# A vision-transformer layer on one core: an earlier store of the table, and small work moved from VectorE to ScalarE

### Which function is being tuned?

```python
h = layernorm(patches(x) @ w_tok + b_tok) * gamma + beta
a = layernorm_no_affine(h)                       # eps 1e-5
h = h + attention(a)                             # q, k l2-normalised over tokens; w_qkv, w_attn, b_attn
f = layernorm_no_affine(h)
scores = relu(f.mean(axis=1) @ w1.T) @ w2.T      # (64, 3072)
mask = one at the 768 largest of softmax(scores), else zero
hid = relu((f @ w_mfc.T) * mask)
out = h + hid @ w_ffn.T
```

### What does the change do?

- SP issues the store of a chunk two steps sooner (`m - TAB_FROM - 2` for `m - TAB_FROM - 4`), in the step in which DVE's step before has finished that chunk.
- The copy of an image's scale and shift (`keep_ln`, 98x4) moves from DVE to ACT, to the end of its step.
- In the search, ACT forms the lower bound and the two trials from the count of trials kept; DVE only makes the verdict (`verdict`, for `narrow`). DVE's count of the first trial moves from the end of a step to the middle of the next one in the first loop.
- In the second loop ACT counts both trials, and DVE none.
- In the first loop PE sums the counts after `project`, not before it.

```diff
-                if 0 <= m - TAB_FROM - 4 < CHUNKS:
-                    store_tab(m - TAB_FROM - 4)
+                if 0 <= m - TAB_FROM - 2 < CHUNKS:
+                    store_tab(m - TAB_FROM - 2)
                 if 0 <= m - TAB_FROM < CHUNKS:
                     load_tab(m - TAB_FROM)
...
+            def keep_ln(m, c):
+
+                act.wait_ge(ln_ready, c)
+                nc.scalar.activation(ffn_ln[0:HALF, m, :, :], ln[0:HALF, 2, :, :], ACT.Copy).then_inc(ffn_ln_kept, 1)
...
+            def next_trials(g, r):
+                starts = 1 if r < HIGH_ROUNDS else 2
+                turn = turn_of(r)
+                passed = g * (ROUNDS - 2) + r - starts
+
+                if turn > FIRST_TURN[starts - 1]:
+                    act.wait_ge(kept_ready, g * ROUNDS + r)
+                    nc.scalar.activation(bound[:, :], steps_up[:, :], ACT.Identity, bias=bound[:, :],
+                                         scale=sizes[turn - 1]).then_inc(bound_ready, 1)
+                    act.wait_ge(bound_ready, passed + 1)
+                else:
+                    act.wait_ge(search_ready, 2 * g + starts)
+                nc.scalar.activation(trials[:, :], offsets[:, turn, :], ACT.Identity, bias=bound[:, :],
+                                     scale=1.0).then_inc(trial_ready, 1)
+
             def count_signs(g, r):
 
-                act.wait_ge(trial_ready, g * (ROUNDS + 2) + r + (1 if r < HIGH_ROUNDS else 2))
-                nc.scalar.activation(signs, key, ACT.Sign, bias=trials[:, 1:2], scale=-1.0,
+                act.wait_ge(trial_ready, g * ROUNDS + r + 1)
+                if g == 1:
+                    nc.scalar.activation(signs[0], key, ACT.Sign, bias=trials[:, 0:1], scale=-1.0,
+                                         accum_out=counts[:, 0:1])
+                nc.scalar.activation(signs[1], key, ACT.Sign, bias=trials[:, 1:2], scale=-1.0,
                                      accum_out=counts[:, 1:2]).then_inc(count_act, 1)
...
             def choose(g, k):
                 if 4 <= k < 4 + HIGH_ROUNDS:
+                    next_trials(g, k - 4)
                     count_signs(g, k - 4)
...
                     normalise_h1(n - 3, n)
+                if on(8):
+                    keep_ln(n - 8, n)
...
-            def keep_ln(m, c):
-
-                dve.wait_ge(ln_ready, c)
-                nc.vector.tensor_copy(ffn_ln[0:HALF, m, :, :], ln[0:HALF, 2, :, :]).then_inc(ffn_ln_kept, 1)
...
-            def narrow(g, r):
-                starts = 1 if r < HIGH_ROUNDS else 2
-                turn = r + LOW_ROUNDS - HIGH_ROUNDS if r < HIGH_ROUNDS else r - HIGH_ROUNDS
-                rounds = g * ROUNDS + r
-
-                dve.wait_ge(bound_ready, g * (ROUNDS + 2) + r + starts)
-                nc.vector.tensor_scalar(
-                    next_trials[:, :], offsets[:, turn + 1, :],
-                    bound[:, :], None, ALU.add).then_inc(next_ready, 1)
-                dve.wait_ge(total_done, rounds + 1)
+            def verdict(g, r):
+
+                dve.wait_ge(total_done, g * ROUNDS + r + 1)
                 nc.vector.scalar_tensor_tensor(out=kept[:, :], in0=cross(0, TRIALS), scalar=1.0,
                                                in1=limits[:, :], op0=ALU.mult, op1=ALU.is_lt,
                                                accum_out=steps_up[:, :]).then_inc(kept_ready, 1)
-                dve.wait_ge(kept_ready, rounds + 1)
-                dve.wait_ge(next_ready, rounds + 1)
-                size = step_size[:, turn:turn + 1]
-                nc.vector.scalar_tensor_tensor(out=trials[:, :], in0=size.to_broadcast([P, TRIALS]),
-                                               scalar=steps_up[:, :], in1=next_trials[:, :], op0=ALU.mult,
-                                               op1=ALU.add).then_inc(trial_ready, 1)
-                nc.vector.scalar_tensor_tensor(out=bound[:, :], in0=size, scalar=steps_up[:, :], in1=bound[:, :],
-                                               op0=ALU.mult, op1=ALU.add).then_inc(bound_ready, 1)
+
+            def last_bound(g, r, out):
+                dve.wait_ge(kept_ready, g * ROUNDS + r + 1)
+                dve.wait_ge(count_act, g * ROUNDS + r + 1)
+                then(nc.vector.scalar_tensor_tensor(out=out, in0=steps_up[:, :], scalar=1.0, in1=bound[:, :],
+                                                    op0=ALU.mult, op1=ALU.add))
...
+            def choose_count(g, k):
+                if 5 <= k < 5 + HIGH_ROUNDS:
+                    count_below(g, k - 5)
+                if 6 + HIGH_ROUNDS <= k < 6 + ROUNDS:
+                    count_below(g, k - 6)
...
                     aggregate(n, [k for k, lag in ((2, 8), (1, 3), (0, 1)) if on(lag)], collected(n))
+                choose_count(0, n - SELECT_FROM)
                 if on(6):
                     attention_products(n - 6, p)
...
-                if on(8):
-                    keep_ln(n - 8, n)
                 choose(0, n - SELECT_FROM)
...
             def total(g, r):
 
-                pe.wait_ge(count_ready, g * ROUNDS + r + 1)
+                if g == 0:
+                    pe.wait_ge(count_ready, r + 1)
                 pe.wait_ge(count_act, g * ROUNDS + r + 1)
...
-                choose(0, n - SELECT_FROM)
                 if on(7):
                     project(n - 7, (n - 7) % 2)
+                choose(0, n - SELECT_FROM)
```

More of the change, by code:

```diff
@@ L113, in vit_tower @@
         unread = [below.bitcast(U16)[:, t * FQ:(t + 1) * FQ] for t in range(2)]
-        signs = tied.bitcast(F16)[:, 0:FQ]
+        signs = [tied.bitcast(F16)[:, t * FQ:(t + 1) * FQ] for t in range(2)]
         lo_T = sb("lo_T", [P, NG, B], I32)
@@ L193, in vit_tower @@
         others = sb("others", [P, 1])
-        offsets = sb("offsets", [P, LOW_ROUNDS + 1, TRIALS])
-        step_size = sb("step_size", [P, LOW_ROUNDS])
+        offsets = sb("offsets", [P, LOW_ROUNDS, TRIALS])
         limits = sb("limits", [P, TRIALS])
-        first_limits = sb("first_limits", [P, TRIALS])
-        weights = sb("weights", [P, TRIALS])
+        first_limits = sb("first_limits", [P, GROUPS, TRIALS])
+        weights = sb("weights", [P, GROUPS, TRIALS])
         trials = sb("trials", [P, TRIALS])
-        next_trials = sb("next_trials", [P, TRIALS])
         kept = sb("kept", [P, TRIALS])
@@ L312, in vit_tower @@
         bound_ready = sem("bound_ready")
-        next_ready = sem("next_ready")
+        search_ready = sem("search_ready")
         wtok_h_ready = sem("wtok_h_ready")
@@ L385, in sel_span, with turn_of @@
             return ps[rows, CROSS, SEL_AT:SEL_AT + SPAN]
+        sizes = [float((TRIALS + 1) ** (LOW_ROUNDS - 1 - r)) for r in range(LOW_ROUNDS)]
+        FIRST_TURN = LOW_ROUNDS - HIGH_ROUNDS, 0
+        def turn_of(r):
+            return r + FIRST_TURN[0] if r < HIGH_ROUNDS else r - HIGH_ROUNDS
         def members(g):
@@ L517, in _ @@
             for r in range(LOW_ROUNDS):
-                size = float((TRIALS + 1) ** (LOW_ROUNDS - 1 - r))
-                pool.memset(step_size[:, r:r + 1], size)
                 for t in range(TRIALS):
-                    pool.memset(offsets[:, r, t:t + 1], (t + 1) * size - 0.5)
-            pool.memset(offsets[:, LOW_ROUNDS, :], 0.0)
+                    pool.memset(offsets[:, r, t:t + 1], (t + 1) * sizes[r] - 0.5)
             pool.memset(ones, 1.0)
@@ L712, in sum_exponents @@
                 act.wait_ge(count_act, g * ROUNDS + HIGH_ROUNDS)
-                nc.scalar.activation(signs, dist, ACT.Exp, scale=1.0, accum_out=exp_sum[:, :]).then_inc(exp_sum_ready, 1)
+                nc.scalar.activation(signs[0], dist, ACT.Exp, scale=1.0, accum_out=exp_sum[:, :]).then_inc(exp_sum_ready, 1)
             def log_of_sum(g):
@@ L726, in choose @@
                 if 5 + HIGH_ROUNDS <= k < 5 + ROUNDS:
+                    next_trials(g, k - 5)
                     count_signs(g, k - 5)
@@ L817, in _ @@
             nc.vector.memset(squares[:, :, :], 1.0)
[L819 to L822, removed]
+            for t, below_count, sign_sum in ((first_limits, K - 0.5, 2 * K - F - 0.5), (weights, 1.0, 2.0)):
+                nc.vector.memset(t[:, 0, 0:1], below_count)
+                nc.vector.memset(t[:, 0, 1:2], sign_sum)
+                last = nc.vector.memset(t[:, 1, :], sign_sum)
+            last.then_inc(fills_set, 1)
             def collect(k, m, source, ready):
@@ L990, in distances, with start_search @@
                 then(nc.vector.tensor_scalar(key, dist_bits[:, :, 1], 2 ** 15 - 1, None, ALU.bitwise_and))
[L991 to L995, removed]
+                then(nc.vector.tensor_copy(limits[:, :], first_limits[:, g, :]))
+            def start_search():
+                nc.vector.memset(bound[:, :], 0.0).then_inc(search_ready, 1)
             def count_below(g, r):
-                dve.wait_ge(trial_ready, g * (ROUNDS + 2) + r + (1 if r < HIGH_ROUNDS else 2))
+                dve.wait_ge(trial_ready, g * ROUNDS + r + 1)
```

(42 more changed lines are left out.)

### What does the profiler show before the change?

The page is one execution under the profiler, slowest core; times in us unless marked ns, Lnnn a source line. Parts: engine busy times, 40 slices in busy tenths (PEclk is TensorE's granted clock), DMA queues, the critical chain, the costliest instruction groups (busy, mean ns, idle before and its releaser), DMA issues. The chain is left out here.

```text
span 1527.6 us, 35772 instructions
## 1 busy us (share of the span) xinstructions
PE 1187.6 (78%) x12724; PEld 1099.1 (72%) x12724; DVE 1098.1 (72%) x3301; ACT 775.0 (51%) x2304; POOL 783.2 (51%) x899
## 2 busy tenths in 40 slices
PE   0746565676665689888778788589899899999998
PEld 0635464565564688777667677489889899999998
DVE  1625555444444688898888898689899988878784
ACT  2533333333333466665676665155665455555555
POOL 3713333333222465554544441377677777777774
PEclk9977767757767798999998997599999999999999
DMA  7953333333333366655444400356555566666664
GB/s 158 211 127 96 98 90 90 88 96 99 99 97 100 92 165 157 157 142 133 127 122 121 123 22 21 94 171 182 159 171 172 151 182 185 189 191 188 182 187 120
DMA packets 180038, 204.55 MB, mean 134 GB/s; under 512 B 25931, under 2 KB 161334, under 8 KB 179862
## 3 DMA queue, kind: packets, MB, share of 16 engines
q1 hardware_dynamic: 148118, 117.10, 30.3%
q0 software_dynamic: 24576, 75.52, 17.0%
q10 hardware_dynamic: 7168, 9.64, 2.1%
HBM read 168.56 MB, written 23.99 MB: 126 GB/s over the span
## 5 line engine op out<-in xcount | busy, mean ns | idle before, releaser
L602 POOL DMA_INDIRECT arena<-ffn_table,index x384 | 401.5, 1046 | 151.8 <-issue 103.3
L564 POOL TENSOR_TENSOR sqsk<-sums 128x2 f32<-128x2 f32 x64 | 12.7, 198 | 437.5 <-ACT act_junk L671 437.5
L1272 PE MATMUL ps<-wtok_h,split 128*98 128x192 f16 x768 | 214.5, 279 | 0.0
L1271 PE MATMUL ps<-wtok_l,split 128*98 128x192 f16 x768 | 214.1, 279 | 0.0
L1270 PE MATMUL ps<-wtok_h,split 128*98 128x192 f16 x768 | 213.3, 278 | 0.0
L1290 PE MATMUL ps<-hnT_h,wq_ah 128*128 128x196 f16 (+1 forms) x320 | 93.1, 291 | 148.9 <-ACT k L677 144.8
L1520 PE MATMUL ps<-arena,work 128*98 128x192 f16 x768 | 190.7, 248 | 11.5 <-DVE work L1210 11.0
L787 ACT ACTIVATE work<-ps 128x392 f16<-128x392 f32 x192 | 95.4, 497 | 198.9 <-PE ps L1296 189.3
L1522 PE MATMUL ps<-arena,work 128*98 128x192 f16 x768 | 190.4, 248 | 0.0
L1521 PE MATMUL ps<-arena,work 128*98 128x192 f16 x768 | 190.4, 248 | 0.0
L1290 PEld LDWEIGHTS ps<-hnT_h,wq_ah 128*128 128x128 f16 (+1 forms) x320 | 35.0, 109 | 187.8 <-issue 180.3
(11 more groups left out here) (230 smaller groups left out, 4186.5 us busy)
## 6 DMA issues: line engine op xcount, KB each, us to landing
landing<-in_x_dram SPq DMA_DIRECT2D x258, 196.0 KB, 4.0
work<-in_x_dram SPq DMA_DIRECT2D x126, 196.0 KB, 4.0
split<-split SPq DMA_DIRECT2D x192, 49.0 KB, 1.9
stream<-fresh ACTq DMA_DIRECT2D x64, 147.0 KB
h<-stream SPq DMA_DIRECT2D x64, 147.0 KB
out_dram<-fresh SPq DMA_DIRECT2D x64, 147.0 KB
arena<-ffn_table,index POOLq DMA_INDIRECT x384
ffn_table<-tab_rows SPq DMA_DIRECT2D x24, 192.0 KB, 4.1
```

The lines of the kernel that those rows point to most:

```text
L602: pool.indirect_dma_start(gathered[g][:, s, :], None, table, bass.IndirectOffsetOnAxis(index[m % 2][:, s:s + 1], 0)).then_inc(rows_in[g], 16)
L1271: nc.tensor.matmul(o, x_h[:, u, j // 2, half, j % 2], wtok_l[:, j, :], start=False, stop=False)
L1272: last = nc.tensor.matmul(o, x_l[:, u, j // 2, half, j % 2], wtok_h[:, j, :], start=False, stop=(j == JM - 1))
```

### What were the times without the change?

| | before |
|---|---|
| time, median of 3 | 1528.44 us (1526.8 to 1533.01) |
| profiled execution | 1529.38 us, span 1527.6 us |
| PE busy | 1187.6 us, 78% |
| DVE busy | 1098.1 us, 72% |
| ACT busy | 775.0 us, 51% |
| POOL busy | 783.2 us, 51% |
| mean granted clock of PE | 0.879 of full speed |

### Faster or slower?

Change in run time: -12.3%.

| | before | after |
|---|---|---|
| time, median of 3 | 1528.44 us | 1341.4 us (1340.61 to 1342.16) |
| ratio | | 0.877 (95% interval 0.874 to 0.880) |
| profiled execution, span | 1529.38 us, 1527.6 us | 1341.4 us, 1339.6 us |
| mean granted clock of PE | 0.879 | 0.939 |

A forecast was written before the change was run, and what follows sets the result against it. The prediction held that no engine is full in the table's stage and ACT's wait for an older chunk's store sets the step. Its sum was 1528 - 175 (table) - 25 (search) - 5 (second loop) = 1323 us, range 1280 to 1360.

The forecast's parts named there:

- The forecast's danger: Table's stage: ACT's 2.0 us a step wait for DVE's scale and shift grows by all the store's wait gives back.
- the second loop is held mostly by PE: Second loop: PE mostly sets its time, so the change gains only 5 us there.
- its rival: ACT's wait for DVE grows, ACT's added work (73 x 0.3 us, 40 rounds of about 1 us) shows: 1590 us; slower 0.02.
- the first terms: Table's stage, 175 us off as the store's wait goes; search, 25 us off at 1.3 us over 20 rounds.
- The main term: Table's stage: without ACT's wait for the late store, steps fall from 19.4 to 11.0 us; 175 of 184 us counted.

### Why was the prediction right about the gain and wrong about the second loop?

**The main cause: a buffer that came free too late.** Of the 188 us of span that the change gained, 184 came from the table's stage. ACT had waited 183.8 us in all for a chunk's store to land before it could write the buffer again. With the store issued two steps sooner and nothing else changed, the time fell from 1531.1 to 1345.5 us and that wait to nothing; with the store left late and four buffers in place of two it fell to 1344.6 us. The prediction subtracted the wait from the step, 19.4 - 8.4 = 11.0 us, and checked it against steps of 10.9 us without a table; the step came out at 11.4. It took 175 us and left 9 for ACT's new copy; the stage gave 184, and the rest of the change costs 2 us there (263.1 us for 261.1 with the store's step alone). The rest of the change as a whole is worth 2 us of span: 31 gained in the search of the first loop, 30 lost in the second loop.

**What stood behind the wait.** The forecast's danger was that ACT's wait for DVE's scale and shift would grow in its place. Just after the change it is the longest wait of the stage (total us, times, longest us; 120 to 300 us):

```profile
ACT hn L627 <- DVE ln L879: 72.8, 15, 4.9
```

That is 4.9 us a step, but before the change it was just as long (100 to 480 us):

```profile
ACT hn L625 <- DVE ln L849: 92.1, 19, 4.9
```

At 92.1/19 = 4.8 us a step it was already there, beside the store's wait and not hidden under it, and it didn't grow. More than half of it is a stall, which the change leaves alone: the DVE instruction that ACT waits for, 98x6 elements with two operands in SBUF, stands behind POOL's subtraction and ends within 0.03 us of it. Its group from 120 to 300 us after the change (busy us, mean ns):

```profile
L879 DVE SCALAR_TENSOR_TENSOR ln<-mv,ln 98x6 f32<-98x6 f32 x16 | 46.7, 2916 | 0.6
```

Where the subtraction isn't under way it takes 0.17 to 0.29 us.

**The copy of scale and shift.** The prediction took the copy's 2.1 us on DVE for a stall behind POOL's long subtraction, which might pass to the next instruction, and so credited nothing outside the search. In the steps between the table and the search it was so: 182.5 us became 178.8, and the next product on DVE went from 422 to 1667 ns a time. On ACT the copy takes 189 ns. In the search of the first loop the prediction took 25 us, 1.3 a round, a size for which it gave no working; the trace gave 31, and most steps of the search went from 11.7 us to between 9.3 and 9.5. With the copy put back on DVE, ahead of the verdict on the trials, that stretch grew by 34.8 us, from 249.4 to 284.2; so the copy's leaving explains the whole gain. The prediction also gave a share to the three small DVE operations that became two on ACT; with the copy back on DVE, their move and the new places of DVE's count and PE's sum together cost 3.5 us (284.2 us for 280.7 with the store's step alone). The stall still lasts until POOL's subtraction ends, but now comes behind the verdict and not ahead of it, so the next round's trials no longer wait for it.

**The step that failed: "the second loop is held mostly by PE".** The prediction gave that loop 5 us of gain; it took 30.4 us more. ACT's added work, put ahead of copies for which PE waits, made it longer. The prediction named no wait of the loop's search steps; the page before shows PE mostly 9 tenths busy there, and a busy share doesn't tell what ends last in a step. It counted the work added to ACT, about 1 us a round, in its rival alone, where another wait had to grow first. PE's longest waits in these steps, before (1000 to 1180 us) and after (808 to 990 us):

```profile
PE ps L1492 <- ACT work L779: 15.2, 20, 1.4
```
```profile
PE ps L1506 <- ACT work L808: 39.1, 17, 3.3
```

PE waited 0.8 us a step for ACT's copies of the transposed rows already before, and 2.3 us after. The step is a ring: PE's product, ACT's rectification and copy of the tokens, ACT's part of the search, ACT's copies of the rows, PE's transposes and next product. The ring without the search took 7.7 us in both kernels; ACT's part of the search in it went from 0.94 to 2.50 us (a second count of 0.93, bound and trials of 0.65), and 20 rounds of 1.56 us make 31 us. ACT had room elsewhere in the step: it waits 2.5 us there for PE. With the same work put behind ACT's copies, and PE's sum of the counts behind its product, the loop took 542.0 us and the kernel 1304.8; the two moves aren't told apart. With one of the two counts put back on DVE the loop took 572.0 us.

**The sum.** Forecast -175, -25 and -5; measured -184, -31 (and -4 in the quiet steps) and +30. The errors of the first terms hid half of the last one's, and the time, 1341 us for 1323, stayed in the range of 1280 to 1360. The main term was right by its mechanism; that the total came so near is in part luck.

### What carries over to other kernels?

When an engine waits for a store, ask first whether the buffer or the transfer is late: issuing the store in the first step in which its data are ready, or two more buffers, gave the same 186 us here. Before work is moved to an engine that looks half idle, find where in that engine's order it will stand: ACT was busy 51% of the span before, and still its 1.56 us of new work made the step of the second loop 1.57 us longer, since it stood ahead of copies for which PE waited. When a small instruction takes microseconds, as the copy of 98x4 elements did here, look for what it waits for: moved away, it left its wait to the next DVE instruction with two operands in SBUF, and what the move gained is what had stood between the two.

### What did the runs show of the hardware?

A copy of 98x4 elements took 0.15 to 0.17 us on DVE where POOL's 3.2 us subtraction wasn't under way (39 of 64 before the change). Begun under it, the copy took 2.4 to 2.9 us and ended within 0.03 us of the subtraction's end (25 of 64). On ACT it took 187 to 206 ns always. What surprised was how selective the stall is: within one step a DVE reciprocal of 0.16 us and a verdict of 0.15 us, with one operand read from PSUM, passed during POOL's subtraction, and the product of two SBUF operands right behind them took 2.79 us for its usual 0.42.

The granted clock of PE was lower where PE waited more: 0.69 of full speed in the mean from 300 to 480 us before, with PE busy 118 of 180 us, and 0.90 from 120 to 300 us after, in the same stage, with 149 of 180.
